# Joining two program blocks, reordering VectorE's additions and moving one ScalarE copy in a fused cross-attention and feed-forward kernel

### What does this kernel compute?

```python
x = x + attention(layernorm(x), ctx, mask)     # q, k, v products; scores clipped; softmax; Wo; scaled; layer norm
h = layernorm(x)
h = fwht(h * SU_ug) / 64                       # over 512
u = h @ W_up.T   * (Wscale_ug[:2048] * 64)     # 2048 columns
g = h @ W_gate.T * (Wscale_ug[2048:] * 64)
h = fwht(silu(g) * u * SU_dp) / 64             # over 2048
x = x + h @ W_down.T * (Wscale_dp * 64)
```

### What does the change do?

1. Both parts stand in one block, without the barrier. Their semaphores live until the end of the program. What the barrier had ensured is now waited for: SyncE's and GpSimd's queues wait, before their first loads, for the last weighted values and row sums; VectorE before its first operation, and TensorE before its first down product, wait for ScalarE's last copies of the two accumulator banks.
2. VectorE's additions for the second pair of batches (1 to 4 before the three sums of the first round's gate, 5 after them) become: additions 1 and 2, first sum, addition 3, second and third sum, additions 4 and 5.
3. ScalarE's third gate copy of the second round (n = 1) moves from that round's own start to ahead of the fourth high-part conversion of the first round.

The diff, without the lines of which only the indentation changes:

```diff
 class Mem:
-    def __init__(self, nc, stack, prefix):
-        self.nc, self.stack, self.prefix = nc, stack, prefix
+    def __init__(self, nc, stack, prefix, sems=None):
+        self.nc, self.stack, self.prefix, self.kept = nc, stack, prefix, sems or stack
...
     def sem(self, name):
-        return self.stack.enter_context(self.nc.semaphore(f"{self.prefix}_{name}"))
+        return self.kept.enter_context(self.nc.semaphore(f"{self.prefix}_{name}"))
...
-def context(nc, io, scr, proj, chain, hand):
+def context(nc, block, sems, io, scr, proj, chain, hand):
...
-        m = Mem(nc, stack, "cx")
+        m = Mem(nc, stack, "cx", sems)
...
-        with nc.Block() as block:
...
+        return Attended(values_done, B * STEPS, sums_done, B * HC * SUMS, acc_out, tot_out, B * HC)
+
+class Attended:
+    def __init__(self, values, steps, sums, passes, acc_out, tot_out, groups):
+        self.values, self.steps, self.sums, self.passes = values, steps, sums, passes
+        self.acc_out, self.tot_out, self.groups = acc_out, tot_out, groups
+
+    def keys_free(self, eng):
+        eng.wait_ge(self.values, self.steps)
+        eng.wait_ge(self.sums, self.passes)
+
+    def banks_read(self, eng):
+        eng.wait_ge(self.acc_out, self.groups)
+        eng.wait_ge(self.tot_out, self.groups)
...
-def ffn(nc, io, scr, out, chain, hand):
+def ffn(nc, block, sems, io, scr, out, chain, hand, attended):
...
-        m = Mem(nc, stack, "ff")
+        m = Mem(nc, stack, "ff", sems)
...
-        with nc.Block() as block:
...
@@ SyncE @@
+            attended.keys_free(sp)
             sp.wait_ge(chain.wo_in, B * 16)
...
@@ GpSimd @@
+            attended.keys_free(pool)
             chain.load_heads(pool, scr, room, LAST)
...
@@ ScalarE @@
             def gate(n):
-                for k in range(2 if n else 0, 3):
+                for k in range((0, 3)[n] if n < 2 else 2, 3):
                     copy(n, 1, k)
...
                 for k in range(HELD):
                     if n + 1 < SU and k >= 2:
                         copy(n + 1, 1, k - 2)
+                    if n == 0 and k == 3:
+                        copy(1, 1, 2)
                     act.wait_ge(hf_done, units(n, k + 1))
                     nc.scalar.activation(own_held(n)[k][:, 0], own_weighed(n)[k][:, 1], ACT.Copy).then_inc(h_hi, 1)
...
@@ VectorE @@
+            attended.banks_read(dve)
             dve.wait_ge(hand.wd_in, 48)
...
             dve.wait_ge(gate_done, UN)
-            for k in range(1, 5):
-                turned[1].add(nc, dve, k)
-            gate(0)
-            turned[1].add(nc, dve, 5)
+            for k in (1, 2):
+                turned[1].add(nc, dve, k)
+            sum_of(0, 1, 0)
+            turned[1].add(nc, dve, 3)
+            sum_of(0, 1, 1)
+            sum_of(0, 1, 2)
+            for k in (4, 5):
+                turned[1].add(nc, dve, k)
             accumulate(LAST)
...
@@ TensorE, in down(u) @@
                 if u == 0:
                     pe.wait_ge(hand.wd_in, 48)
+                    attended.banks_read(pe)
...
-        context(nc, io, scr, proj, chain, hand)
-        ffn(nc, io, scr, out, chain, hand)
+        with nc.Block() as block:
+            attended = context(nc, block, stack, io, scr, proj, chain, hand)
+            ffn(nc, block, stack, io, scr, out, chain, hand, attended)
```

More of the change, by code:

```diff
@@ new lines, in _, with load_down @@
+        @block.gpsimd
+        def _(pool):
+            def load_down(g):
+                pool.dma_start(wds[:].bitcast(F32), scr["wd"][:, g * GC:(g + 1) * GC]).then_inc(wd_in, 16)
+            attended.keys_free(pool)
+            chain.load_heads(pool, scr, room, LAST)
+            chain.load_rows(pool, io, room, LAST)
+            chain.load_wo(pool, scr, room, LAST)
+            pool.wait_ge(chain.c_done, B * HC)
+            sums.load(pool, io, 1, 1)
+            sums.load(pool, io, 1, 0)
+            pool.wait_ge(down_done, UN)
+            load_down(1)
+            for g in range(2, GR):
+                n = (g - 1) * PAIRS - 1
+                pool.wait_ge(part_done, parts(n, 1, 4))
+                sums.load(pool, io, g, 1)
+                pool.wait_ge(part_done, parts(n, 0, 4))
+                sums.load(pool, io, g, 0)
+                pool.wait_ge(down_done, downs(n))
+                load_down(g)
@@ new lines, in _, with beside, unit, copy @@
+        @block.scalar
+        def _(act):
+            def beside(u):
+                if u == 1:
+                    chain.front_hi(nc, act, room, LAST)
+                    turned[0].split_hi(nc, act, 1)
+                elif u == 2:
+                    chain.root(nc, act, LAST, 0)
+                elif u == 5:
+                    chain.rotated_hi(nc, act, room, LAST, range(2))
+                    sums.split_hi(nc, act, 1, 1)
+                    chain.rotated_hi(nc, act, room, LAST, range(2, HC))
+                    act.wait_ge(last_out, 16)
+                    act.wait_ge(chain.xn_done, B * ST)
+                    for n in Turned.SPLIT[1:-1]:
+                        turned[0].split_hi(nc, act, n)
+                elif u == 6:
+                    turned[0].split_hi(nc, act, Turned.SPLIT[-1])
+                    sums.split_hi(nc, act, 1, 0)
+            def unit(u):
+                if u == 5:
+                    chain.signs(nc, act, room, LAST)
+                act.wait_ge(gate_done, u + 1)
+                at_least(act, hf_done, u - 1)
+                nc.scalar.activation(silu[u % 2][:], gp[buffer(u)][:], ACT.Silu, scale=scale[:, 1, u % GC:u % GC + 1]).then_inc(silu_done, 1)
+                if u == 4:
+                    chain.root(nc, act, LAST, 1)
+                act.wait_ge(hf_done, u + 1)
+                at_least(act, down_done, u - 1)
+                nc.scalar.activation(hs[u % 2][:, 0], hf[u % 2][:], ACT.Copy).then_inc(h_hi, 1)
+                beside(u)
+            def copy(n, w, k):
+                product = (1, 5, 6)[k]
+                act.wait_ge(hf_done, max(UN, units(n - 1, k + 1)))
+                if w == 0:
+                    act.wait_ge(silu_done, units(n, k + 1))
+                act.wait_ge(part_done, parts(n, w, product))
+                nc.scalar.activation(kept[k][:], part_banks[w][Sums.BANK[product]][:], ACT.Copy).then_inc(copied, 1)
+            def gate(n):
+                for k in range((0, 3)[n] if n < 2 else 2, 3):
+                    copy(n, 1, k)
+                for k, (src, need, value) in enumerate((
+                        (kept[0], summed, three(n, 1, 1)), (kept[1], summed, three(n, 1, 2)),
+                        (kept[2], summed, three(n, 1, 3)), (part_banks[1][0], part_done, parts(n, 1, 4)))):
+                    col = group_of(n) * GC + KEYS[k][0]
+                    act.wait_ge(need, value)
+                    nc.scalar.activation(gates[k][:], src[:], ACT.Silu, scale=scale[:, 1, col:col + 1]).then_inc(silu_done, 1)
+            def upper(n):
+                for k in range(3):
+                    copy(n, 0, k)
+                if n == 0:
+                    for k in (2, 4):
+                        turned[1].split_hi(nc, act, k)
+                for k in range(HELD):
+                    if n + 1 < SU and k >= 2:
+                        copy(n + 1, 1, k - 2)
+                    if n == 0 and k == 3:
+                        copy(1, 1, 2)
+                    act.wait_ge(hf_done, units(n, k + 1))
+                    nc.scalar.activation(own_held(n)[k][:, 0], own_weighed(n)[k][:, 1], ACT.Copy).then_inc(h_hi, 1)
+            chain.warm_up(nc, act, ACT.Silu)
+            act.wait_ge(hand.wd_in, 48)
+            for u in range(UN):
+                unit(u)
+            for n in range(SU):
+                gate(n)
+                if n == 0:
+                    for k in (1, 3):
+                        turned[1].split_hi(nc, act, k)
+                elif n % PAIRS == 0:
+                    sums.split_hi(nc, act, group_of(n), 0)
+                elif n < SU - 1:
+                    sums.split_hi(nc, act, group_of(n) + 1, 1)
+                upper(n)
@@ new lines, in _, with accumulate, beside, unit @@
+        @block.vector
+        def _(dve):
+            def accumulate(s, tiles=None):
+                b = BATCHES[s]
+                if s < B:
+                    dve.wait_ge(down_done, (s + 1) * GC)
+                if s >= len(BATCHES) - 2:
+                    dve.wait_ge(end_in[b % 2], 16)
+                else:
+                    dve.wait_ge(x1_in[b % 2], (1 + sum(x % 2 == b % 2 for x in BATCHES[:s])) * 16)
+                for j in tiles or ((2, 3, 0, 1) if s == LAST else range(ST)):
+                    bank = yp[j]
+                    if s >= B:
+                        k = (s - B) % 2 * ST + j
+                        bank = row_banks[k % len(row_banks)]
+                        dve.wait_ge(down_done, downs((s - B) // 2, k + 1))
+                    nc.vector.tensor_tensor(rows_tile(s)[:, j], bank[:], rows_tile(s)[:, j], ALU.add).then_inc(y_read, 1)
```

(232 more changed lines are left out.)

1389 lines of the change are left out of this document (551 added, 838 removed).

### What does the profiler show before the change?

One profiled execution on the slowest core, in us unless ns is written; L12 is line 12 of the kernel. 1 busy time (PEld: TensorE's weight loads), 2 busy tenths in 40 slices (PEclk: granted clock), 3 DMA queues, 4 the chain that ended last, 5 costly groups with the idle time before them and its releaser, 6 DMA issues. The chain is left out here.

```text
span 1436.4 us, 25138 instructions
## 1 busy us (share of the span) xinstructions
PE 1411.4 (98%) x10354; PEld 956.8 (67%) x10354; DVE 1108.1 (77%) x1659; ACT 813.2 (57%) x1021; POOL 90.1 (6%) x129
## 2 busy tenths in 40 slices
PE   9999999999999999999999999999999999999999
PEld 7886333788333688333589433487788888888887
DVE  7684999885999895899886799888865565655655
ACT  4345999435999635899635799624532333323331
POOL 1010000100000100000100000110010010100100
PEclk9999999999999999999999999999999999999999
DMA  8554000626100425100324600174345554455544
GB/s 263 145 207 157 9 10 10 190 93 227 45 10 10 148 88 188 38 17 10 107 101 165 265 10 17 43 267 150 114 147 190 180 204 158 146 191 180 205 157 176
DMA packets 54993, 180.91 MB, mean 126 GB/s; under 512 B 11248, under 2 KB 25840, under 8 KB 42720
## 3 DMA queue, kind: packets, MB, share of 16 engines
q1 hardware_dynamic: 39760, 116.08, 22.4%
q0 software_dynamic: 15120, 63.23, 13.1%
HBM read 111.97 MB, written 67.31 MB: 125 GB/s over the span
## 5 line engine op out<-in xcount | busy, mean ns | idle before, releaser
L1009 ACT ACTIVATE cx_probs<-cx_sc,proj_mbias 128x1024 f32<-128x1024 f32 (+1 forms) x416 | 442.8, 1113 | 48.5 <-PE cx_sc L1289 25.3
L1155 DVE TENSOR_SCALAR cx_probs<-cx_probs 128x1024 f32<-128x1024 f32 (+1 forms) x416 | 270.5, 688 | 51.2 <-ACT cx_probs L1009 49.7
L1121 DVE TENSOR_TENSOR cx_padd<-cx_probs,cx_probs 128x1024 f32<-128x1024 f32 x192 | 234.6, 1222 | 0.9
L1289 PEld LDWEIGHTS cx_sc<-cx_q,cx_kt 32*128 32x128 f32 (+1 forms) x2496 | 104.2, 180 | 192.0 <-ACT cx_probs L1009 172.4
L1312 PE MATMUL cx_acc<-cx_probs,cx_vt 128*32 128x512 f32 (+1 forms) x1664 | 218.1, 596 | 3.7 <-DVE cx_probs L1155 3.7
L1289 PE MATMUL cx_sc<-cx_q,cx_kt 32*128 32x512 f32 (+1 forms) x2496 | 206.9, 425 | 10.3 <-ACT cx_probs L1009 7.1
L140 PE MATMUL ff_yp<-hand_wds,ff_held 128*128 128x512 f32 x624 | 143.7, 390 | 0.1
L140 PEld LDWEIGHTS ff_yp<-hand_wds,ff_held 128*128 128x128 f32 x624 | 117.1, 188 | 24.7 <-DVE ff_kept L1842 0.5
L1775 DVE TENSOR_TENSOR ff_x<-ff_yp,ff_x 128x512 f32<-128x512 f32 x120 | 80.7, 689 | 58.1 <-PE ff_yp L140 58.1
L1324 PE MATMUL cx_tot<-cx_padd,cx_ones 128*32 128x256 f32 x1536 | 120.9, 390 | 0.0
L953 ACT ACTIVATE cx_kt<-cx_sc,proj_bk 128x256 fp32r<-128x256 f32 (+1 forms) x96 | 44.1, 478 | 69.8 <-PE cx_sc L140 69.2
(11 more groups left out here) (298 smaller groups left out, 2076.4 us busy)
## 6 DMA issues: line engine op xcount, KB each, us to landing
ff_x<-scr_x SPq DMA_DIRECT2D x30, 1024.0 KB, 4.9
scr_x<-ff_x SPq DMA_DIRECT2D x28, 1024.0 KB, 4.0
proj_raw<-in_ctxT SPq DMA_DIRECT2D x20, 512.0 KB, 5.7
hand_wds<-scr_wd POOLq DMA_DIRECT2D x7, 1024.0 KB, 9.8
scr_q<-cx_q SPq DMA_DIRECT2D x3, 2048.0 KB, 6.3
cx_wo<-scr_wo POOLq DMA_DIRECT2D x3, 2048.0 KB, 13.4
scr_xs<-cx_xs POOLq DMA_DIRECT2D x3, 2048.0 KB, 7.9
cx_q<-scr_q SPq DMA_DIRECT2D x3, 1536.0 KB, 9.8
```

What stands on the lines that cost most here:

```text
L1009: nc.scalar.activation(prob(N)[0:r], bank_of(n)[0:r], ACT.Exp, bias=mbias[0:r, b, t:t + 1], scale=SCALE).then_inc(exp_done, 1)
L1121: nc.vector.tensor_tensor(padd[z][(g * QP + j) % 2][:], prob(2 * i + z)[:], prob(2 * i + 2 + z)[:], ALU.add).then_inc(added[z], 1)
L1155: nc.vector.tensor_scalar(prob(N)[0:r], prob(N)[0:r], LOW, HIGH, ALU.max, ALU.min).then_inc(clip_done, 1)
L1289: last = nc.tensor.matmul(bank_of(2 * i + h // 2)[0:r, h % 2], kt[own, z, c, t * P:t * P + r], q[own, y, c], start=n == 0, stop=n == 2)
```

### How fast was the old version?

| | before |
|---|---|
| time, median of 3 runs | 1441.11 us (1439.07 to 1441.19) |
| profiled execution | 1438.35 us, span 1436.4 us |
| PE busy | 1411.4 us, 98% |
| PEld busy | 956.8 us, 67% |
| DVE busy | 1108.1 us, 77% |
| ACT busy | 813.2 us, 57% |
| granted TensorE clock | 0.999 |
| chain that ended last | PE 33%, DVE 2%, issue 1%, ACT 0% |

### Faster or slower?

New time over old: 0.9983, so close to no change.

The changed kernel takes 1436.89 us (median of 20 runs, 1435.12 to 1439.70), the kernel before, timed again beside it, 1439.11 us (20 runs, 1437.12 to 1441.41). The ratio is 0.9983, 95% interval 0.9977 to 0.9990: 2.2 us less. The prediction took 1.9 us off the first three runs' median of 1441.11 us and named 1439.2 us, 1437.4 at the lowest, which the changed kernel's median passes by 0.5 us.

A forecast was written before the change was run, and what follows sets the result against it. The prediction took TensorE to bound the kernel where the change acts, busy but for three waits. Its terms, 1.1 + 1.0 - 0.2 = 1.9 us less than 1441.11 us, gave 1439.2 us, between 1437.4 and 1440.7 us.

The forecast's parts named there:

- The barrier: Before the first up products: they follow the last row sums at once, later stages keep their distances; gain 1.1 us.
- VectorE's additions: First round, before product 4: the two sums end about 1.2 us sooner, with addition 4 behind them; gain 1.0 us.
- a release: First round, before product 4: some 0.1 us of the idle 1.13 us that the earlier sums would not cover.
- ScalarE's moved copy: Second round: product 7 loses its 0.4 us wait, but product 4 is held instead; 0.2 us lost in all.
- The forecast chain: Second round: fourth conversion 0.6 us later, so VectorE's low parts and the two sums behind it are delayed, holding product 4.
- The three terms: Barrier gain 1.1 us, sums gain 1.0 us, copy loss 0.2 us: together 1.9 us less.
- within 0.2%: Whole kernel: time within 0.2% of before, chance 0.73; faster by over 0.2% had 0.23, slower 0.04.
- The slower way: Shifted loads of the last batch's heads, or second-round VectorE delay of some 3 us, outweigh gains: 1442.5 us; slower, chance 0.04.

### Why the prediction missed although its mechanism was right

- **The measured gain.** Against the kernel before, timed beside it, the change saves 2.2 us (1436.89 against 1439.11 us, medians of 20 runs; ratio 0.9983, 0.9977 to 0.9990). Its main cause is that idle time of TensorE is gone: in the stretch from the last row sums of attention to the first down products of the rounds it had waited 1.1 us at the barrier and 1.1 us for VectorE's second sum, and both waits are gone. The stretch fell from 118.79 to 116.50 us.
- **The barrier, forecast at 1.1 us: right.** The first up products were to follow the last row sums at once. The gap from the last row sums to the first up product went from 2.60 to 1.41 us; with the blocks joined alone it fell by the same 1.19 us, and nothing that follows got shorter. With the wait for ScalarE's last copy put back before TensorE's first product, 0.83 us of it returned. The barrier had cost mostly a wait for a result that the next product did not need.
- **VectorE's additions, forecast at 1.0 us: right, slightly small.** Two sums that product 4 waits for were to end one addition sooner. The first round's gate products took 9.66 instead of 10.90 us, and 9.67 us with the additions alone reordered. The gain is 1.24 us, more than the whole idle time of 1.13 us, so the 0.1 us that was kept back for a release was not needed. The addition made later cost nothing, as VectorE had idled there (2.78 us before the row additions, now 1.14 us).
- **ScalarE's moved copy, forecast at 0.2 us lost: right in kind, too large in the changed kernel.** In the second round product 7 starts 0.60 us sooner in its round, and the part from it to the down products is 0.69 us longer, a loss of 0.09 us; with the copy moved alone the loss was 0.18 us. The forecast chain (the later conversion delays VectorE's low part, and this the sums for product 4) was shown by moving the low part behind the sums: the 0.48 us wait vanished and the stretch fell by 0.70 us.
- **The step that failed is the level from which the sum was taken.** The three terms gave 1.9 us against 2.2 measured, but they were subtracted from 1441.11 us, the median of three runs of before. Over 20 runs, those three included, it is 1439.11 us: two of the three lay in the highest group (1441.1 to 1441.4 us, 5 of the 20), which was bad luck. A sign was at hand, though: the profiled execution, from which the three terms were read, had taken 1438.35 us. Had the sum started from 1439.11 us, it would have given 1437.2 us, 0.3 us from the result. With the terms as they were measured (1.19 + 1.24 - 0.09 = 2.34 us) but the same start, it would have given 1438.8 us, still 1.9 us too high. The range, 1437.4 to 1440.7 us, was built around the same high level and missed the median by 0.5 us.
- **What makes the level jump.** In each batch TensorE idles 0.79 and 1.20 us at the start of the scores, for ScalarE, and there the granted clock falls in some executions to 0.50, the 1.2 GHz level, for under 4 us: in one batch of four in the traced execution of before, in two in that of the changed kernel. From the first scores to the last row sums of attention, in which nothing was changed, it took 791.8 us with the one fall and 792.7 us with the two. With warm matmuls (extra ones, whose result is overwritten) that fit into the two waits the clock stayed at full speed in the traces, that part took 789.9 and 790.0 us, and the times lay at 1434.36 to 1434.94 us in 6 of 8 runs. The clock is not all of it: the traced execution of the changed kernel had begun its first scores 0.90 us later than that of before, with the clock at 1.00 until then, and why is open. The forecast spoke of no such effect, though the lowest and highest of the first three runs stood 2.1 us apart, more than its whole gain.
- **What the comparison of busy times would have said.** TensorE's busy time rose by 2.4 us (1411.4 to 1413.8) while the time fell. Before the first scores it rose by 1.3 us (126.7 to 128.1), 1.2 us of it in the first ten matmuls (6.17 to 7.35 us); from there to the last row sums, where the second fall of the clock lies, by 1.1 us (777.8 to 778.9); in the two parts behind, the changed one among them, by no more than 0.1 us. The Trainium skill, "Trainium Kernel Development and Optimization", section "Performance Expectations", calls matmul busy time a bad metric for how close a kernel is to the roofline, because matmuls are pipelined. In these two traces it misleads too, though by another cause, matmuls that took longer.
- **The forecast of "within 0.2%" as the likeliest outcome** fits the ratio's estimate, 0.17% less, but the interval (0.9977 to 0.9990) reaches past 0.2%. The slower way, through loads or a delay on VectorE of some 3 us, did not come: the eight units took 82.65 against 82.60 us, and the wait before product 4 of the second round was 0.48 us. Its price of 1442.5 us was also loosely reckoned, as 3 us less the gains of 2.1 us give 1442.0 us.

### What carries over to other kernels?

When a change is worth less than the spread of single runs, take its size from the distance between two marks on the bounding engine in the traces, and the level from more than three runs or from runs of the same granted clock. The idle time in a timeline was less than what the wait cost here: 1.13 us idle were 1.24 us of the stretch, and 0.48 us were 0.70. At a barrier ask which waits the next instruction truly needs: here most of its cost was a wait for a copy that came into play eleven microseconds later, at the first down product. After removing a wait, follow the moved operation to the next product that waits for the same engine; moving one of VectorE's low parts (0.69 us) behind the sums and filling TensorE's idle time at the start of the scores with warm matmuls brought the kernel to 1433.59 us, the lowest median of all and 5.4 us under before (ratio 0.9961, 0.9949 to 0.9974).

### What did the runs show of the hardware that was not expected?

- TensorE's granted clock fell from full speed to 0.50 after two waits of 0.8 and 1.2 us with 0.97 us of score products between them: PE was busy 1.21 us between 578 and 580 us of the span and 0.80 us between 580 and 582 us, where the fall begins. The same pattern stands in every batch, yet in the trace of before the clock fell in the third alone, in that of the changed kernel in the first and third, and in that of the changed kernel without the moved copy in the second and fourth. None of 78 runs of before had a mean clock of 1.000; with either wait filled by warm matmuls nine of ten had. The Trainium skill, "TensorE: Matmul & The Clock Gate", section "Loop structure matters more than you think", sets a long wait for a DMA against VectorE's copy of a result, which leaves the clock up when the next matmuls follow at once. Here they do not follow at once, and waits for ScalarE alone came before the fall.
- Warm matmuls cost as much as they save when they overfill the wait: float32 calls of 128x512 took 0.94 us each, two records a call, and 0.83 us too many in each of four batches gave back the whole gain (1437.78 us against 1434.48 us with shorter ones).
- The part between the marks of the eight units, untouched in all runs, took 82.58 to 82.71 us in twelve traces and 83.03 and 83.21 us in two; the second has a wait of 0.38 us for VectorE's `ff_hf`. Its cause is open.
